# Weights rounded by the DMA on their way into SBUF, and the first four groups taken one weight half at a time

### Which function is being tuned?

```python
xn = layernorm(x)                        # over the 1024 channels
q, k, v = xn @ wq.T, xn @ wk.T, xn @ wv.T
qf, kf = elu(q) + 1, elu(k) + 1
kv = sum over rows of kf^T v             # per head
out = (qf @ kv) / (qf . sum(kf) + 1e-6)
attn = out @ wo.T + bo
xr = mu_r * xn + (1 - mu_r) * xn_prev    # xn_prev: one row earlier
xk = mu_k * xn + (1 - mu_k) * xn_prev
ffn = sigmoid(xr @ W_r.T) * (relu(xk @ W_k.T) ** 2 @ W_v.T)
y = x + attn + ffn
```

### What does the change do?

The host lays each weight out as 128 partitions x 8 chunks of input channels x 1024 output channels, in f32. GpSimd issues DMAs that round to bf16 and write straight into the weight's place in SBUF, each for a half of 512 output channels: wk and wv at the start, and the ten halves of the other five at one per four groups, from the sixth group on. The staging casts, the transposes of weights, their copies, the bf16 copies in HBM and the transposing DMAs are gone. The first four groups now run in the order: first half of wk for all four, second half of wk, first half of wv, second half of wv; from the fifth group on the order is as it was. kf_tm and v_tm get four buffers instead of two, and the PSUM banks rotate through four in the first groups. The diff, cut to its core (the helpers on VectorE and ScalarE count by job in the same way):

```diff
-P2W = ["wo", "wq", "wkf", "wr", "wvf"]
+P2W = ["wq", "wkf", "wo", "wr", "wvf"]
...
-    w_h = {nm: nc.dram_tensor(nm, [C, C], F32, kind="ExternalInput").ap()
+    w_h = {nm: nc.dram_tensor(nm, [128, NCH, C], F32, kind="ExternalInput").ap()
...
-    wbf_h = {nm: nc.dram_tensor("wbf_" + nm, [C, C], BF16, kind="Internal").ap()
-             for nm in P2W}
...
-    wst = [sb("wst%d" % i, [128, C], F32, c1) for i in range(4)]
...
-    wcb = [sb("wcb%d" % i, [128, C], BF16, c1) for i in range(2)]
...
+    kf_tm = [sb("kf_tm%d" % i, [128, C], BF16, c1) for i in range(4)]
+    v_tm = [sb("v_tm%d" % i, [128, NCH, VW], BF16, c1) for i in range(4)]
...
+    def job(gg, h):
+
+        return 4 * h + gg if gg < GPT else 2 * gg + h
...
-        def w_transposes(i):
...
+        def k_half(gg, h):
+            n, q = job(gg, h), gg // GPT % 2
+            ts = slice(16 + gg % GPT * 128, 144 + gg % GPT * 128)
+            if 4 <= n < 8:
+                pe.wait_ge(sem["dv_kf"], n - 3)
+            elif 8 <= n < 10:
+                pe.wait_ge(sem["ac_v"], n - 3)
+            elif n >= 10:
+                pe.wait_ge(sem["dv_kf"], n - 1)
+            b = n % 4 if n < 8 else h
...
-        def k_half(gg, h):
-            q, ts = gg // GPT % 2, slice(16 + gg % GPT * 128, 144 + gg % GPT * 128)
-            if gg > 0:
-                pe.wait_ge(sem["dv_kf"], 2 * (gg - 1) + h + 1)
-            for c in range(NCH):
-                m = pe.matmul(PS[h][:, :], XF[q][:, c, ts], WT["wk"][:, c, HS[h]],
+                m = pe.matmul(PS[b][:, :], XF[q][:, c, ts], WT["wk"][:, c, HS[h]],
                               start=(c == 0), stop=(c == NCH - 1))
             m.then_inc(sem["pe_k"], 1)
 
         def v_half(gg, h):
-            q, ts = gg // GPT % 2, slice(16 + gg % GPT * 128, 144 + gg % GPT * 128)
-            if gg > 0:
-                pe.wait_ge(sem["ac_v"], 2 * (gg - 1) + h + 1)
+            n, q = job(gg, h), gg // GPT % 2
+            ts = slice(16 + gg % GPT * 128, 144 + gg % GPT * 128)
+            if n < 4:
+                pe.wait_ge(sem["dv_kf"], n + 5)
+            elif n < 8:
+                pe.wait_ge(sem["ac_v"], n - 3)
+            else:
+                pe.wait_ge(sem["ac_v"], n - 1)
+            b = n % 4 if n < 8 else 2 + h
             for c in range(NCH):
-                m = pe.matmul(PS[2 + h][:, :], XF[q][:, c, ts], WT["wv"][:, c, HS[h]],
+                m = pe.matmul(PS[b][:, :], XF[q][:, c, ts], WT["wv"][:, c, HS[h]],
                               start=(c == 0), stop=(c == NCH - 1))
             m.then_inc(sem["pe_v"], 1)
 
         def kv(gg):
-            g, p = gg % NG, gg % 2
-            pe.wait_ge(sem["dv_kf"], 2 * gg + 2)
-            pe.wait_ge(sem["ac_v"], 2 * gg + 2)
-            if gg == 0:
-                pe.wait_ge(sem["dv_wt"], NWB)
-            elif g == 0:
+            g, p = gg % NG, gg % 4
+            pe.wait_ge(sem["dv_kf"], job(gg, 1) + 1)
+            pe.wait_ge(sem["ac_v"], job(gg, 1) + 1)
+            if gg > 0 and g == 0:
                 pe.wait_ge(sem["dv_ext"], gg // NG)
...
         pe.wait_ge(sem["d_id"], 16)
-        for i in range(4):
-            w_transposes(i)
         x_transposes(0)
-        for gg in range(NGG):
+
+        for h in range(2):
+            pe.wait_ge(sem["d_wk%d" % h], 16)
+            for gg in range(GPT):
+                if h == 0:
+                    pe.wait_ge(sem["dv_xt"], gg + 1)
+                k_half(gg, h)
+                if h == 0 and gg + 1 < GPT:
+                    x_transposes(gg + 1)
+        for h in range(2):
+            pe.wait_ge(sem["d_wv%d" % h], 16)
+            for gg in range(GPT):
+                v_half(gg, h)
+                if h == 0 and gg == 3:
+                    x_transposes(GPT)
+                if h == 1 and gg > 0:
+                    kv(gg - 1)
+        for gg in range(GPT, NGG):
             pe.wait_ge(sem["dv_xt"], gg + 1)
             for h in range(2):
-                if gg == 0:
-                    pe.wait_ge(sem["dv_wt"], 4 + 8 * h)
                 k_half(gg, h)
-                if gg == 0:
-                    for i in range(4 + 8 * h, 8 + 8 * h):
-                        w_transposes(i)
-                    pe.wait_ge(sem["dv_wt"], 8 + 8 * h)
                 v_half(gg, h)
                 if h == 0 and gg + 1 < NGG:
                     x_transposes(gg + 1)
-                if h == 0 and gg == 0:
-                    for i in range(8, 12):
-                        w_transposes(i)
-            if gg > 0:
-                kv(gg - 1)
+            kv(gg - 1)
         kv(NGG - 1)
...
-        stats(0)
-        apply(0)
-        for i in range(4):
-            w_evacuate(i)
-        x_evacuate(0)
-        stats(1)
-        apply(1)
-        for i in range(4, 8):
-            w_evacuate(i)
-        for gg in range(NGG):
-            if gg > 0:
+        for gg in range(3):
+            stats(gg)
+            apply(gg)
+            x_evacuate(gg)
+        for h in range(2):
+            for gg in range(GPT):
+                k_min(gg, h)
+                if h == 0 and gg == 0:
+                    stats(3)
+                    apply(3)
+                    x_evacuate(3)
+                if h == 1 and gg == 0:
+                    stats(4)
+                    apply(4)
+                if h == 1 and gg == 2:
+                    stats(5)
+                k_feature(gg, h)
+        x_evacuate(4)
+        apply(5)
+        dve.wait_ge(sem["d_mu"], 16)
+        dve.tensor_scalar(omu, mu, -1.0, 1.0, ALU.mult, ALU.add)
+        for gg in range(GPT, NGG):
+            if gg > GPT:
...
-        def w_cast(i):
-            act.wait_ge(sem["d_w%d" % (i % 4)], 16 * (i // 4 + 1))
-            if i >= 2:
-                act.wait_ge(sem["pe_wt"], i - 1)
-            act.activation(wcb[i % 2], wst[i % 4], AF.Identity).then_inc(sem["ac_wc"], 1)
...
-        sums(0)
-        rstd(0)
-        for i in range(4):
-            w_cast(i)
-        sums(1)
-        rstd(1)
-        for i in range(4, 8):
-            w_cast(i)
-        sums(2)
-        for gg in range(NGG):
-            if gg > 0:
-                v_evacuate(gg - 1, 1)
-            if gg == 0:
-                for i in range(8, 12):
-                    w_cast(i)
+        for gg in range(3):
+            sums(gg)
+            rstd(gg)
+        for h in range(2):
+            for gg in range(GPT):
+                k_exp(gg, h)
+                if h == 0 and gg == 0:
+                    sums(3)
+                    rstd(3)
+                if h == 0 and gg == 2:
+                    sums(4)
+                if h == 1 and gg == 0:
+                    rstd(4)
+                    sums(5)
+        rstd(5)
+        for h in range(2):
+            for gg in range(GPT):
+                if h == 0 and gg == 2:
+                    sums(6)
+                if (h, gg) != (1, 3):
+                    v_evacuate(gg, h)
+        for gg in range(GPT, NGG):
+            v_evacuate(gg - 1, 1)
...
-        gp.wait_ge(sem["ac_wc"], NWB)
-        for nm in P2W:
-            gp.dma_start(wbf_h[nm], w_h[nm]).then_inc(sem["d_cast"], 16)
+
+        for nm in ("wk", "wv"):
+            for h in range(2):
+                gp.dma_start(WT[nm][:, :, HS[h]], w_h[nm][:, :, HS[h]]).then_inc(
+                    sem["d_%s%d" % (nm, h)], 16)
+        for j, nm in enumerate(P2W):
+            for h in range(2):
+                gp.wait_ge(sem["pe_k"], 2 * (6 + 4 * (2 * j + h)))
+                gp.dma_start(WT[nm][:, :, HS[h]], w_h[nm][:, :, HS[h]]).then_inc(
+                    sem["d_wt"], 16)
...
-        def load_w(i):
-            nm, b = WBLK[i]
-            if i >= 4:
-                sp.wait_ge(sem["ac_wc"], i - 3)
-            sp.dma_start(wst[i % 4], w_h[nm][b * 128:(b + 1) * 128, :]).then_inc(
-                sem["d_w%d" % (i % 4)], 16)
...
-        load_x(0)
-        for i in range(4):
-            load_w(i)
-        load_x(1)
+        for gg in range(4):
+            load_x(gg)
...
-            if 6 <= gg < 6 + NCH * len(P2W):
-                j, c = (gg - 6) // NCH, (gg - 6) % NCH
-                if c == 0:
-                    sp.wait_ge(sem["d_cast"], 16 * len(P2W))
-                nm = P2W[j]
-                sp.dma_start(WT[nm][:, c, :], wbf_h[nm][:, c * 128:(c + 1) * 128],
-                             transpose=True).then_inc(sem["d_wt"], 16)
...
+    def blocks(a):
+        return np.ascontiguousarray(w(a).reshape(C, C // 128, 128).transpose(2, 1, 0))
```

More of the change, by code:

```diff
@@ L12 @@
 WNAMES = ["wq", "wk", "wv", "wo", "wr", "wkf", "wvf"]
-P2W = ["wo", "wq", "wkf", "wr", "wvf"]
+P2W = ["wq", "wkf", "wo", "wr", "wvf"]
 SEM_NAMES = [
[2 rows of a table removed]
+    "d_id", "d_mu", "d_bcm", "d_bo", "d_wk0", "d_wk1", "d_wv0", "d_wv1", "d_wt", "d_x0", "d_x1", "d_x2", "d_x3", "d_xn0", "d_xn1",
     "d_xf0", "d_xf1", "d_r0", "d_r1", "d_r2", "d_y0", "d_y1", "d_y2",
-    "pe_wt", "pe_t", "pe_k", "pe_v", "pe_kv",
+    "pe_t", "pe_k", "pe_v", "pe_kv",
```

(98 more changed lines are left out.)

### What did one profiled run look like?

One profiled execution on the slowest core, in us unless ns is written; L12 is line 12 of the kernel. 1 busy time (PEld: TensorE's weight loads), 2 busy tenths in 40 slices (PEclk: granted clock), 3 DMA queues, 4 the chain that ended last, 5 costly groups with the idle time before them and its releaser, 6 DMA issues.

```text
span 1839.6 us, 27333 instructions; the slowest of 8 cores (1827.5 to 1839.6 us)
## 1 busy us (share of the span) xinstructions
PE 1727.9 (94%) x8624; PEld 792.2 (43%) x8624; DVE 1150.0 (63%) x1780; ACT 813.4 (44%) x1442; POOL 158.1 (9%) x73
## 2 busy tenths in 40 slices
PE   3726999999999799999999999999999999999998
PEld 2312455545555344444444444444444444444443
DVE  3313555565555667677676676776766767667663
ACT  5313566656666543433434434334344343443441
POOL 0000000000000101111020111111111102111110
PEclk8756899999999999999999999999999999999999
DMA  8897446554423302132231221311312222123111
GB/s 243 112 122 148 110 121 156 121 145 126 128 91 104 116 1 89 50 93 69 59 104 47 70 90 49 92 69 47 111 40 81 69 66 96 56 61 109 41 58 58
DMA packets 106475, 166.38 MB, mean 90 GB/s; under 512 B 46480, under 2 KB 79248, under 8 KB 106016
## 3 DMA queue, kind: packets, MB, share of 16 engines
q1 hardware_dynamic: 105936, 154.17, 29.2%
q0 software_dynamic: 400, 10.49, 5.0%
HBM read 114.30 MB, written 60.82 MB: 95 GB/s over the span
## 4 chain that ended last, share of the span: by engine, by line
PE 88%; DMA 4%; another core or an unknown queue 3%; DVE 2%; issue 1%; ACT 1%; SPq 0%; DVEq 0%; ACTq 0%
PE B L286 12%; PE B L298 12%; PE B L228 12%; PE B L308 12%; PE B L252 12%; PE B L149 11%; PE B L158 10%; DMA x_tm<-x 2%; PE B L240 2%; PE B L260 2%; PE B L172 1%; PE B L130 1%; DMA mu_sb<-mu 1%; DMA wst<-wk 1%
## 5 line engine op out<-in xcount | busy, mean ns | idle before, releaser
L149 PE MATMUL B<-WT_wk,XF 128*128 128x512 bf16 x1024 | 256.3, 396 | 63.8 <-DVE XF L361 59.3
L664 POOL TENSOR_TENSOR xb<-xb,bo_bc 128x1024 f32<-128x1024 f32 x64 | 154.7, 2418 | 1604.0 <-DMA xb<-x 1024.4
L647 ACT ACTIVATE th<-B 128x512 f32<-128x512 f32 x128 | 76.4, 597 | 410.2 <-PE B L286 255.4
L158 PE MATMUL B<-WT_wv,XF 128*128 128x512 bf16 x1024 | 253.4, 392 | 1.9 <-DVE WT_wv L352 1.9
L286 PE MATMUL B<-WT_wr,xr 128*128 128x512 bf16 x1024 | 242.1, 379 | 0.0
L298 PE MATMUL B<-WT_wvf,k_act 128*128 128x512 bf16 x1024 | 242.0, 379 | 0.0
L252 PE MATMUL B<-xk,WT_wkf 128*128 128x512 bf16 x1024 | 232.9, 379 | 0.0
L228 PE MATMUL B<-XF,WT_wq 128*128 128x512 bf16 x1024 | 224.4, 380 | 0.0
L374 DVE SCALAR_TENSOR_TENSOR kf_tm<-B,eT 128x512 bf16<-128x512 f32 x128 | 88.6, 692 | 202.9 <-ACT eT L560 201.5
L511 DVE SCALAR_TENSOR_TENSOR th<-th,B 128x512 f32<-128x512 f32 x128 | 87.9, 687 | 158.6 <-PE B L298 157.9
L149 PEld LDWEIGHTS B<-WT_wk,XF 128*128 128x128 bf16 x1024 | 97.7, 101 | 164.1 <-issue 88.6
(11 more groups left out here) (75 smaller groups left out, 1933.2 us busy)
## 6 DMA issues: line engine op xcount, KB each, us to landing
x_tm<-x SPq DMA_DIRECT2D x64, 512.0 KB, 4.2
xb<-x SPq DMA_DIRECT2D x64, 512.0 KB, 4.1
y<-xb SPq DMA_DIRECT2D x64, 512.0 KB, 2.7
xnt<-XF SPq DMA_DIRECT2D x16, 1024.0 KB, 6.7
XF<-xnt SPq DMA_DIRECT2D x14, 1056.0 KB, 10.6
wst<-wk SPq DMA_DIRECT2D x8, 512.0 KB, 8.4
wst<-wv SPq DMA_DIRECT2D x8, 512.0 KB, 5.1
wbf_wo<-wo POOLq DMA_DIRECT2D x1, 2048.0 KB, 21.4
```

Of the source, the lines that this page charges most:

```text
L149: m = pe.matmul(PS[h][:, :], XF[q][:, c, ts], WT["wk"][:, c, HS[h]], start=(c == 0), stop=(c == NCH - 1))
L158: m = pe.matmul(PS[2 + h][:, :], XF[q][:, c, ts], WT["wv"][:, c, HS[h]], start=(c == 0), stop=(c == NCH - 1))
L664: gp.tensor_tensor(xb[ga % 3], xb[ga % 3], bo_bc, ALU.add).then_inc(sem["gp_xb"], 1)
```

### What were the times without the change?

| what | value |
| --- | --- |
| median of 3 runs | 1836.68 us |
| the profiled execution | 1841.6 us |
| its span on the slowest core | 1839.6 us |
| PE busy | 1727.9 us (94%) |
| VectorE busy | 1150.0 us (63%) |
| ScalarE busy | 813.4 us (44%) |
| GpSimd busy | 158.1 us (9%) |
| PE share of the chain that ended last | 88% |

### What was predicted before the run?

TensorE was taken to bound the kernel almost everywhere, but to starve in early phase 1 behind late x loads. From 1836.7 us, 70 us saved less 2 us given back left about 1769 us, range 1751 to 1792.

### What happened to the run time?

The changed kernel is faster: the ratio to the kernel before is 0.96, with a 95% interval of 0.9566 to 0.9633, which is about 1763 us against 1836.68 us (1836.68 x 0.96). The profiled execution took 1758.88 us, with a span of 1757.3 us on its slowest core, number 6; before, the slowest was core 5 with 1839.6 us.

What follows compares the result with a forecast made beforehand.

Steps and rivals of the forecast that it cites:

- 58.3 us of gaps: Three TensorE idle gaps before the fifth, sixth and seventh groups of phase 1: 15.88, 27.79 and 14.59 us, predicted to go.
- the last step: At the three gaps in phase 1, each was said to be ended by VectorE's copy of transposed rows into XF.
- The sum: Start of phase 1: first half weight at 28 us, then 42 and 6 us; group five near 76, group seven at 95.
- 42 us of work: First four groups: 16 half products at 2.27 us, with transposes and key-value products, taking 42 us.
- 6 us of low clock and short waits: First four groups: 6 us added for the low clock at the beginning and for short waits.
- The pace: Steady phase 1 before the change: 9.46 us from one group of 128 rows to the next, 2.27 us a half product.
- The saving at group seven: Group seven of phase 1 was to start at 95 us instead of 164.70, saving 70 us.
- Later halves hide: The ten remaining weight halves, issued four groups (38 us) apart, should each hide behind prefetched x.
- 9.6 us a half: Weight loads: a half weight should take half of the 19.25 us between whole-weight casts, 9.6 us.
- gave back 2 us: Later weight halves: 2 us taken off the saving for x loads that meet a half.
- the halves taken in turn: First four groups: each later weight half arrives about as fast as four products and their transposes use up the previous one.
- The other side: GpSimd's small descriptors land halves in about 25 us, first groups wait some 60 us more, near 1830 us; within 2%: 0.07.

### Why was the prediction right?

**The bound and its cause.** The prediction said that TensorE starved behind x loads crowded out by five back-to-back casts of whole weights, and that 58.3 us of gaps would go. That is the main cause of the gain, and it was shown from two sides. With the five casts spread nine groups apart, each weight's transposing DMAs behind its cast, and nothing else changed, the kernel before took 1780.3 us, 3.0 of the change's 4.0 per cent, and on core 6 the longest x load landed after 19.2 us instead of 88.1. With the casts left in their burst but cut into half weights, and SyncE's wait for them moved out of the way, it took 1798.01 us: 20.0 us of gaps were left of 64.1, and the longest x load landed after 29.2 us. Either of these two edits alone left the time where it was (ratios 0.9979 and 0.9998).

**How x was held up.** The DMA records of the kernel before show it. The casts' data went in 320 packets of 32 KB; cut into halves, in 10,240 of 1 KB, with no byte less to move. Between 60 and 130 us core 6 began 224 of the large packets, 4.7 us each on average, and 256 packets of x of 4 KB, 0.3 us each: about one for one. An x load has 128 packets, and a whole cast 64, so by this an x load gets through while two casts pass. That is an estimate of 38.5 us from the 19.25 us between two casts; the first two late loads landed 39.6 us apart, at 94.1 and 133.7 us. The Trainium skill, on the page DMA: Bandwidth & Descriptors, section Queues, rings and completion order, says that an engine takes turns between queues and finishes a whole packet before it switches. The trace agrees, by those 224 and 256 packets.

**How it reached TensorE.** The prediction had only the last step, VectorE's copy into XF. TensorE's gap before the fifth group was not a wait for that group's own rows, which had landed before 50 us. ScalarE, which works in program order, waited for the rows of the seventh group; they landed at 94.1 us, and TensorE went on at 98.94.

**The sum.** The prediction let the first half weight land at 28 us, group five start near 76 and group seven at 95; the first product started at 28.73, group five at 76.51, group seven at 92.12. Two terms in it were off and nearly cancelled, so that group five came so close to its forecast is luck. The sum had 42 us of work and 6 us of low clock and short waits. The pace, 2.27 us for eight matmuls and 9.46 us a group, was read on a core whose granted clock was 0.82 in that stretch; the changed kernel needs 1.89 us and 7.8 us (84.31 - 76.51). On the other side TensorE was busy for only 37.69 us of the 48.5 us from 28 to 76.51, low clock included, and paused for the rest, with its longest pause, 4.82 us, for the normalized rows of the fourth group. The saving at group seven was put at 70 us and was 72.6 from the core that the prediction was read on, 70.5 from core 6 (162.62 to 92.12).

**What the sum left out.** Behind group seven the profiled core of before ran at a mean clock of 0.78 for another 56.3 us, and the two profiled spans differ by 9.7 us more. On core 6, which did not, 1664.9 us were left from the start of group seven before and 1665.2 after, and the spans are 70.2 us apart.

**Later halves hide.** The prediction took 9.6 us a half and gave back 2 us. A later half took about 12 us beside x, x landed after at most 13.8 us, and no gap followed. Issuing them far apart was not what made them harmless: in the profiled execution with all ten in one burst six of eight cores took 1751.9 to 1756.1 us. The two other cores took 25 us more at a lower clock (0.82 against 1.00 over 144 us), and whether the burst had a part in that stays open.

**The order of the first groups.** The prediction's sum had the halves taken in turn, each used up about as fast as the next arrives. The halves did land 7.6 to 10 us apart, but TensorE waited for the first alone; each of the others was there more than 10 us before its first product. With the first four groups in the old order, the rest of the change in place, the kernel took 1759.24 us (ratio 0.9584), so the new order earned nothing. In the old order TensorE waited for every half, the last until 47.19 us, and then ran without a pause; in the new one it paused again and again for VectorE's results instead, and group five came no sooner (76.51 against 74.13 on core 6).

**What stays open.** Spreading the casts leaves 1 per cent to the change. On core 6 that is 8.8 us (1766.1 - 1757.3), of which 4.0 are there when group five starts (80.49 against 76.51). On the slowest core of that kernel, at 1780.1 us, one stall of 14.9 us followed an x load that landed 27.6 us after issue beside a single whole cast. No run shows what the change would bring if only ScalarE took its steps in another order, and none parts small packets from a larger number of casts.

The other side, with halves of 25 us each and a time near 1830 us, did not come: the four opening halves were all in SBUF 50.9 us after issue.

### What carries over to other kernels?

When an engine that should be fed by prefetched loads starves, look at the landing times of those loads beside other transfers, and at how many packets carry how many bytes there: a bulk copy in few large packets can starve small loads for its whole length, and a copy in small rows, or one spread out, holds them up far less. Look at which engine waits for them first: one that prepares a later group in program order passes the lateness on before the group at hand is done. Look also for the next wait in program order on the queue that issues the loads, since a wait for the bulk copy ahead of a load holds it just as well. One repair alone measured nothing (0.9979 and 0.9998), and both together 0.9805.

### What did the runs show of the hardware?

A queue that only issues DMAs can itself be held: one x load's issue instruction took 38.3 us on SyncE beside the casts of whole weights, and 3.1 us at most beside the same casts in halves. And a gap has a second price, the first products behind it: on core 6 of the kernel before, eight matmuls took 3.57 us behind a gap of 19.57 us, at a granted clock of 0.50 (the 1.2 GHz level), where its steady pace is 1.89.
